# First head group: the maximum of two key chunks as a + relu(b - a), from scores with stored key differences

## The edit

In the chunk stage, for each pair of chunks (even c, odd c + 1), the fp32 keys of head group 0 in the odd chunk minus those in the even chunk are formed, split in two bf16 parts, and stored in a new tensor kd_parts. This takes two copies on ScalarE and two passes on VectorE of 64x512 for each of the 4 pairs. The keys for the maxima of head group 0 are loaded with the odd chunks taken from the differences, by 64 transfers in place of 16. In phase 0 a step ("quad") covers two chunks of keys: TensorE makes the scores d = b - a in banks S0 and S0 + 1 and the scores a in M0 and M0 + 1; ScalarE writes relu(d), 128x1024, to SBUF; VectorE adds a and relu(d) and takes the maximum along the row in one instruction of 128x512, two for each quad. There are 32 quads over 29 slots. The 3 maxima that were done in the last chunk now come in phase 0 too. The maxima of the other three head groups are as before.

```diff
@@ -210,7 +210,21 @@
-EARLY = 3
+QUADS = MAXP // 2
+def quad_groups(jt):
+    return range(*(k * (QUADS + 1) // QUAD_SLOTS for k in (jt, jt + 1))) if jt < QUAD_SLOTS else range(0)
+QUAD_SLOTS = 29
+def quad_part(n):
+    return n // 8 % 2, n // 2 % QW, n // 16 * 2 + n % 2
...
@@ -233,8 +245,7 @@
     n = max_of_slots(phase)
-    done = EARLY if phase == 0 else 0
-    return list(range(done + sum(n[:jt]), done + sum(n[:jt + 1])))
+    return list(range(sum(n[:jt]), sum(n[:jt + 1])))
...
@@ -367,6 +371,10 @@
         xn = q_stage[:].rearrange("p b h n -> p (b h n)").bitcast(F32).rearrange("p (b w n) -> p b w n", b=2, w=QW)
+        k_even, k_diff = arena[0:HG * HD, 4608:5120], acc_sb[0:HG * HD, :]
+        kd = attn_sb[0:HG * HD, 2:4, :].rearrange("p w n -> p (w n)").bitcast(BF16).rearrange("p (t n) -> p t n", t=2)
+        quad_sum = arena[:, 4 * CQ:6 * CQ].rearrange("p (r n) -> p r n", r=2)
+        above = arena[:, 0:4 * CQ].rearrange("p (b r n) -> p b r n", b=2, r=2)
         b_raw, b_mask, b2_last = (attn_sb[:, i, :] for i in range(3))
...
@@ -473,6 +481,18 @@
+            def load_quad_keys(half):
+                pairs = slice(half * NC // 4, (half + 1) * NC // 4)
+                for hp in range(2):
+                    for rg in range(2):
+                        for r, part in enumerate(K_MAX):
+                            at, row = 64 * rg + HD * r, (hp + 2 * rg) * HD
+                            dst = k_max[at:at + HD, hp, :].rearrange("p (j two n) -> p j two n", two=2, n=CQ)
+                            src = k_parts[part, row:row + HD, :].rearrange("p (j two n) -> p j two n", two=2, n=CQ)
+                            diff = kd_parts[part, row:row + HD, :].rearrange("p (j n) -> p j n", n=CQ)
+                            sp.dma_start(dst[:, pairs, 0, :], src[:, pairs, 0, :]).then_inc(d_km_half[half], 16)
+                            sp.dma_start(dst[:, pairs, 1, :], diff[:, pairs, :]).then_inc(d_km_half[half], 16)
             def load_q_max(hg):
...
@@ -508,19 +528,22 @@
                         sp.dma_start(dst.rearrange("t p n -> p t n"), parts[:, s % SPARE]).then_inc(d_parts[s % SPARE], 16)
+                if c % 2:
+                    sp.wait_ge(v_kd, c // 2 + 1)
+                    sp.dma_start(kd_parts[:, :, c // 2 * CQ:(c // 2 + 1) * CQ].rearrange("t p n -> p t n"), kd).then_inc(d_kd, 16)
                 sp.wait_ge(a_vt, 2 * c + 2)
...
                         sp.wait_ge(d_parts[b], 16 * stored(split_of[c, False, 0], b))
-                    for hp in range(2):
-                        load_k_max(0, hp, range(0, NC // 2), d_km_half[0])
+                    sp.wait_ge(d_kd, 16 * NC // 4)
+                    load_quad_keys(0)
                     load_q_max(0)
...
                 sp.wait_ge(d_parts[b], 16 * stored(len(SPLITS), b))
-            for hp in range(2):
-                load_k_max(0, hp, range(NC // 2, NC), d_km_half[1])
+            sp.wait_ge(d_kd, 16 * NC // 2)
+            load_quad_keys(1)
             sp.wait_ge(t_xT, NC)
...
@@ -717,22 +740,16 @@
                 bank = max_bank(hg, i)
-                if hg == 0:
-                    after(pe, v_mx, i if i < EARLY else i - 1)
+                jt, at = slot_of_max(hg, i)
+                if at == 2:
+                    pe.wait_ge(a_exp, ((hg - 1) * NK + jt + 1) * HG)
                 else:
-                    jt, at = slot_of_max(hg, i)
-                    if at == 2:
-                        pe.wait_ge(a_exp, ((hg - 1) * NK + jt + 1) * HG)
-                    else:
-                        pe.wait_ge(v_mx, hg * MAXP + i)
-                    if i == 0:
-                        pe.wait_ge(v_mp, 4 * hg)
-                        after(pe, v_o, hg - 1)
+                    pe.wait_ge(v_mx, hg * MAXP + i)
+                if i == 0:
+                    pe.wait_ge(v_mp, 4 * hg)
+                    after(pe, v_o, hg - 1)
                 if i % (MAXP // 2) == 0:
-                    if hg == 0:
-                        pe.wait_ge(d_km_half[i // 32], 16 * 16)
-                    else:
-                        pe.wait_ge(d_km[i // 32], 8 * 16 * hg)
+                    pe.wait_ge(d_km[i // 32], 8 * 16 * hg)
                 if i == 0:
...
@@ -741,6 +758,33 @@
+            def quad_matmuls(n, odd, bank):
+                hp, w, j = quad_part(n)
+                ch = 2 * j + odd
+                for rg in range(2):
+                    r = slice(64 * rg, 64 * rg + MROWS)
+                    ins = mm(ps[:, bank + rg, :], q_max[r, 0, hp, w * P:w * P + P], k_max[r, hp, ch * CQ:ch * CQ + CQ],
+                             start=True, stop=True)
+                return ins
+            def quad_differences(n):
+                after(pe, a_above, n)
+                if n == 0:
+                    pe.wait_ge(d_qm[0], 16 * 16)
+                if n % (QUADS // 2) == 0:
+                    pe.wait_ge(d_km_half[n // (QUADS // 2)], 32 * 16)
+                quad_matmuls(n, 1, S0).then_inc(t_mdiff, 1)
+            def quad_scores(n):
+                after(pe, v_mx, 2 * n)
+                quad_matmuls(n, 0, M0).then_inc(t_mx, 2)
+            def quad_group(n):
+                if n < QUADS:
+                    quad_differences(n)
+                if n:
+                    quad_scores(n - 1)
             def max_transposed(hg):
...
@@ -750,6 +794,7 @@
                 if h == 0 and jt == 0:
+                    pe.wait_ge(a_above, QUADS)
                     pe.wait_ge(d_q[hg % 2], Q_DMAS * (hg // 2 + 1))
...
@@ -993,6 +1038,9 @@
                 after(pe, v_rest, before_in_bank(s))
+                if t == 0:
+                    after(pe, a_even, (c + 1) // 2)
+                    after(pe, v_diff, (c + 1) // 2 if q else c // 2)
                 at = (0 if q else D) + t * P
...
@@ -1062,9 +1103,12 @@
                 else:
-                    maxima_taken(1)
+                    groups = list(quad_groups(jt))
+                    for n in groups[:1]:
+                        quad_group(n)
                     take(local_steps, [0, 1])
-                    maxima_taken(1)
+                    for n in groups[1:]:
+                        quad_group(n)
                     take(local_steps, [2, 3])
...
@@ -1249,6 +1293,24 @@
+            def even_keys(c):
+                after(act, v_diff, c // 2)
+                if c == 0:
+                    act.wait_ge(v_gate, 1)
+                copy(k_even, ps[0:HG * HD, split_bank(split_of[c, False, 0]), :]).then_inc(a_even, 1)
+            def difference_part(c):
+                act.wait_ge(v_diff, c // 2 + 1)
+                if c == 1:
+                    act.wait_ge(v_lng, 1)
+                after(act, d_kd, 16 * (c // 2))
+                copy(kd[:, 0, :], k_diff).then_inc(a_kd, 1)
+            def quad_above(n):
+                act.wait_ge(t_mdiff, n + 1)
+                after(act, v_mx, 2 * (n - 1))
+                nc.scalar.activation(above[:, n % 2], ps[:, S0:S0 + 2, :], ACT.Relu).then_inc(a_above, 1)
             def second_part(s):
...
@@ -1267,8 +1329,12 @@
                 first_part(split_of[c, False, 0])
+                if c % 2 == 0:
+                    even_keys(c)
                 take(first, [0, 1])
                 second_part(split_of[c, False, 0])
+                if c % 2:
+                    difference_part(c)
                 values_copied(c, 0)
...
@@ -1303,7 +1369,13 @@
                 else:
-                    take(local_steps)
+                    groups = [n for n in quad_groups(jt) if n < QUADS]
+                    for n in groups[:1]:
+                        quad_above(n)
+                    take(local_steps, [0, 1])
+                    for n in groups[1:]:
+                        quad_above(n)
+                    take(local_steps, [2, 3])
                 if phase == NHG and jt == 0:
...
@@ -1375,8 +1447,20 @@
                 dve.wait_ge(a_p1, s + 1)
+                c, q, t = SPLITS[s]
+                if c % 2 == 0 and t == 0:
+                    dve.wait_ge(a_even, c // 2 + 1)
                 v.scalar_tensor_tensor(rest[:, s % 2], ps[:, split_bank(s), :], QSCALE if SPLITS[s][1] else 1.0, parts[:, s % SPARE, 0, :],
                                        ALU.mult, ALU.subtract).then_inc(v_rest, 1)
+            def key_differences(c):
+                dve.wait_ge(a_even, c // 2 + 1)
+                after(dve, v_kd, c // 2)
+                v.tensor_tensor(k_diff, ps[0:HG * HD, split_bank(split_of[c, False, 0]), :], k_even, ALU.subtract).then_inc(v_diff, 1)
+            def difference_rest(c):
+                dve.wait_ge(a_kd, c // 2 + 1)
+                v.tensor_tensor(kd[:, 1, :], k_diff, kd[:, 0, :], ALU.subtract).then_inc(v_kd, 1)
...
@@ -1398,9 +1482,18 @@
+            def quad_reduced(n, rg):
+                hp, w, j = quad_part(n)
+                dve.wait_ge(t_mx, 2 * n + 2)
+                dve.wait_ge(a_above, n + 1)
+                row = rg * HG * QW // 2 + hp * QW + w
```

(40 more changed lines are left out.)

## The program it belongs to

```python
xn = _layernorm(x, axis=-1)
x = x + _L0_attn_ref(xn, ...) + _L0_ffn_ref(xn, ...)

# _L0_attn_ref: b = 1, n = 4096, h = 16 heads, d = 16
qkv = jnp.einsum('bnk,ok->bno', x, g_qkv * qkv_weight)
qkv = qkv.reshape(b, n, 3, h, d)
q, k, v = (jnp.transpose(qkv[:, :, i], (0, 2, 1, 3)) for i in range(3))
dots = jnp.einsum('bhid,bhjd->bhij', q, k) * scale
attn = jax.nn.softmax(dots, axis=-1)
out = jnp.einsum('bhij,bhjd->bhid', attn, v)
out = jnp.einsum('bnk,ok->bno', out, g_w * out_weight) + g_b * out_bias

# _L0_ffn_ref: 2 layers over 2 sequences of 2048 tokens, 8 heads of 64, windows of 128
h = shift_token(x); q, k, v = jnp.split(h @ wqkv, 3, axis=-1)
q, k = rotary_xpos(l2norm(q) * qs, l2norm(k) * ksc)
x = x + local_attention(q, k, v) @ wo
h = layer_norm(shift_token(x)) @ w1 + b1
a, g = jnp.split(h, 2, axis=-1)
x = x + (a * gelu(g)) @ w2 + b2
```

## Baseline

| | before |
|---|---|
| time, median of 3 runs | 868.93 us (868.62 to 873.02) |
| profiled execution: its own time | 872.15 us |
| its span, slowest core (core 2) | 870.3 us |
| TensorE matmul busy | 746.8 us (86%) |
| VectorE busy | 509.0 us (58%) |
| ScalarE busy | 480.5 us (55%) |
| GpSimd busy | 155.6 us (18%) |
| mean granted TensorE clock, core 2 | 0.943 |
| chunk stage | 0 to about 118 us |
| phase 0 | about 118 to 247 us |

### Its profile

One profiled execution on the slowest core, in us unless ns is written; L12 is line 12 of the kernel. 1 busy time (PEld: TensorE's weight loads), 2 busy tenths in 40 slices (PEclk: granted clock), 3 DMA queues, 4 the chain that ended last, 5 costly groups with the idle time before them and its releaser, 6 DMA issues.

```text
span 870.3 us, 10982 instructions; the slowest of 8 cores (856.6 to 870.3 us)
## 1 busy us (share of the span) xinstructions
PE 746.8 (86%) x3882; PEld 314.9 (36%) x3882; DVE 509.0 (58%) x846; ACT 480.5 (55%) x1006; POOL 155.6 (18%) x172
## 2 busy tenths in 40 slices
PE   3797969786879888999879888889997989899988
PEld 2454635432444321334423223222333432333434
DVE  6674567769864658875454776656777553421201
ACT  1554633131444545776563555576764564889682
POOL 2112253023220024111002121241120002411000
PEclk9998987797798999999999999999999998999999
DMA  8686577400330110536524030662312010430000
GB/s 197 183 228 178 159 192 141 78 1 8 53 62 1 28 21 5 135 47 100 104 64 81 1 61 1 85 117 48 49 22 29 12 26 12 87 49 2 1 0 25
DMA packets 37085, 58.60 MB, mean 67 GB/s; under 512 B 6375, under 2 KB 25191, under 8 KB 35747
## 3 DMA queue, kind: packets, MB, share of 16 engines
q1 hardware_dynamic: 31798, 43.87, 26.0%
q0 software_dynamic: 2064, 10.88, 4.4%
q10 hardware_dynamic: 3168, 3.15, 1.4%
HBM read 46.03 MB, written 11.80 MB: 66 GB/s over the span
## 4 chain that ended last, share of the span: by engine, by line
PE 61%; DVE 18%; ACT 10%; issue 6%; DMA 2%; SPq 2%; POOL 1%; ACTq 0%; DVEq 0%; POOLq 0%
PE ps L776 12%; PE ps L764 10%; DVE maxima L1398 10%; PE ps L740 7%; PE ps L930 7%; PE ps L828 6%; ACT arena L1124 4%; PE ps L943 3%; PE ps L865 2%; PE ps L898 2%; PE ps L889 2%; PE ps L877 2%; DMA k_stage<-in_x 2%; PE ps L998 1%; PE ps L861 1%
## 5 line engine op out<-in xcount | busy, mean ns | idle before, releaser
L1398 DVE TENSOR_REDUCE maxima<-ps 128x2 f32<-128x1024 f32 x256 | 310.4, 1222 | 155.5 <-PE ps L740 154.7
L1124 ACT ACTIVATE arena<-ps 128x512 f32<-128x512 f32 x512 | 276.3, 599 | 166.6 <-PE ps L764 165.0
L764 PE MATMUL ps<-q_stage,k_stage 99*128 99x512 bf16 x512 | 162.1, 393 | 23.5 <-ACT arena L1124 13.7
L776 PE MATMUL ps<-arena,v_stage 128*32 128x512 f32 x1024 | 141.5, 626 | 0.0
L740 PE MATMUL ps<-k_max,q_max 64*128 64x512 bf16 x512 | 105.2, 410 | 42.0 <-DVE maxima L1398 31.6
L764 PEld LDWEIGHTS ps<-q_stage,k_stage 99*128 99x128 bf16 x512 | 35.6, 97 | 176.5 <-ACT arena L1124 93.9
L639 POOL TENSOR_TENSOR arena<-arena,tab 128x256 f32<-128x256 f32 x48 | 35.1, 760 | 320.7 <-issue 185.3
L828 PE MATMUL ps<-wqkv,xT 128*128 128x512 f32 x148 | 77.2, 648 | 6.7 <-issue 2.0
L740 PEld LDWEIGHTS ps<-k_max,q_max 64*128 64x128 bf16 x512 | 24.8, 94 | 137.6 <-DVE maxima L1398 82.5
L678 POOL TENSOR_TENSOR e_sb<-e_sb,rsum 128x512 f32<-128x512 f32 x38 | 39.4, 1038 | 170.9 <-DVE rsum L1490 170.9
L930 PE MATMUL ps<-e_sb,w 128*128 128x256 f32 (+3 forms) x240 | 61.4, 400 | 2.0 <-ACT e_sb L1180 2.0
(11 more groups left out here) (148 smaller groups left out, 730.5 us busy)
## 6 DMA issues: line engine op xcount, KB each, us to landing
k_stage<-k_parts SPq DMA_DIRECT2D x96, 128.0 KB, 5.3
k_parts<-k_stage SPq DMA_DIRECT2D x16, 384.0 KB, 4.8
k_max<-k_parts SPq DMA_DIRECT2D x48, 128.0 KB, 5.8
v_in<-v_tiles SPq DMA_DIRECT2D x16, 256.0 KB, 6.0
k_stage<-in_x ACTq DMA_DIRECT2D x6, 512.0 KB, 6.4
wqkv<-in_wqkv POOLq DMA_DIRECT2D x2, 1536.0 KB, 11.5
w<-in_w POOLq DMA_DIRECT2D x2, 1364.0 KB, 10.1
v_tiles<-v_in SPq DMA_DIRECT2D x4, 512.0 KB, 6.1
```

The lines of the kernel that those rows point to most:

```text
L764: mm(ps[:, score_bank(hg, jt, h), :], k_stage[0:KALL, k % RING, h, at:at + P], q_stage[0:KALL, hg % 2, h, :], start=True, stop=True).then_ ...
L776: ins = mm(ps[VE * h:VE * h + VE, ACC, :], v_stage[:, k % 2, jt % KQT, VE * h:VE * h + VE], probs[:, e % PROBS, :], start=(jt == 0), stop= ...
L1124: nc.scalar.activation(probs[:, e % PROBS, :], ps[:, score_bank(hg, jt, h), :], ACT.Exp).then_inc(a_exp, 1)
L1398: v.tensor_reduce(maxima[:].rearrange("p (r x) c -> p r x c", r=2)[:, :, hp * QW + w, ch:ch + 1], ps[:, bank:bank + 2, :], AX.X, ALU.max). ...
```

## Forecast, written ahead of the run

TensorE and VectorE were taken to share the limit from 124 to 247 us. From 868.9 us, minus 9.5 (chain), minus 3 (queues and clock), plus 4.5 (relus and key copies) gave 861 us, range 853 to 870 us.

## Measured

The kernel now needs 2.1% more time.

| | before | after |
|---|---|---|
| median time | 868.95 us | 887.75 us (885.29 to 896.74) |
| ratio, 95% interval | | 1.0212 [1.0139, 1.0285] |
| span of the profiled execution, core 2 | 870.3 us | 886.2 us |
| VectorE busy | 509.0 us | 486.4 us |
| ScalarE busy | 480.5 us | 515.1 us |

The kernel became 18.8 us slower. The last two lines, read core by core from the traces, say where: 4.3 us are lost before phase 0 and 13.5 us in it, 17.8 us in all. They rest on one profiled execution of each kernel, and the one before was itself 3.2 us above its median.

A forecast was written before the change was run, and what follows sets the result against it.

The forecast's parts named there:

- What a fused pass costs: Phase 0 maxima on VectorE: 0.69 us per fused pass against 1.217 us per reduction, so VectorE sheds 34 us.
- The strongest rival named in the forecast: Fused pass over two fp32 operands takes 1 us or more, VectorE sheds almost nothing, kernel 874 us; slower had chance 0.16.
- The relus ahead of the exponentials: ScalarE, phase 0: 32 relus of 1.02 us ahead of the local branch's exponentials, a loss of about 2.5 us.
- The clock: TensorE's clock falls less where it no longer idles; with shorter queues ahead of local row maxima, a 3 us gain.
- 9.5 us from the chain's share of the reductions: VectorE's maxima held 21.9 us of the chain from 95 to 250 us; shrinking to 12.4 gains 9.5 us.
- The chunk stage: Key copies in the chunk stage's chain between TensorE, ScalarE and VectorE, a loss of about 2 us.

## Looking back

### Why the prediction was wrong

The forecast was a gain of 8 us; the kernel lost 18.8 us. The main cause is the place of the relu in ScalarE's program: it stands ahead of the exponentials of the local branch in every slot. With the relu moved behind them, and nothing else changed, the kernel took 872.97 instead of 887.75 us; with the relu in its old place but over half its columns (0.60 instead of 1.02 us) it took 879.38 us, and in the second part of phase 0 each slot became 0.43 us shorter for a relu shorter by 0.42 us. So the loop is: TensorE makes the local scores, the value products and then the difference scores; ScalarE waits for the latter, spends 1.02 us on the relu, and only then on the exponentials for which TensorE waits before the next local scores.

Point by point:

- **What a fused pass costs: right, but for a part left out.** It was put at 0.69 us, like a pass that reads PSUM and SBUF, and took 0.688 us. To it comes a read-out of the maximum of 0.08 us, 5.2 us for the 64, and three maxima moved from the chunk stage into phase 0, so that VectorE was busy in phase 0 for some 26 us less (71 instead of 98 us) and not for 34 us less. The strongest rival named in the forecast, a pass of 1 us or more, did not occur. A slowdown came, but not by this way.
- **The relus ahead of the exponentials: the mechanism was named, the size was wrong, and this is the step that failed.** 2.5 us was allowed; moving the relus gave 14.8 us. The reasoning was that ScalarE was idle for two thirds of the time, so most relus would fall into idle time. But idle time has a place: ScalarE was idle because it waited for the row maxima, and the relu was put just ahead of the instruction that ends this wait. TensorE's wait for these exponentials in phase 0 grew from 2.4 to 3.1 us before to 10.7 to 11.4 us, and fell to 2.7 to 3.9 us when the relus were moved. The slots went from about 3.05 to 3.97 us. The Trainium skill states the rule in "PSUM — Partial Sum Buffer", section "Engine vs sequencer instructions": ScalarE's queue is strictly first in, first out. The trace agrees: the row maximum was ready at 238.47 us, and the exponential began at 239.61 us, behind the relu.
- **The clock: wrong sign.** A gain was expected because TensorE would idle less. It idled more, for 33.3 us of phase 0 on the mean of the cores where it had idled for 22.8 us, and its mean clock there fell from 0.84 to 0.80. The first stretch of local scores shows it most: granted clocks of 0.58 to 0.74 over the 8 cores, and 0.78 to 1.00 with the relu moved. On one core 160 matmuls were busy for 17.12 us at 0.93, and 148 for 22.89 us at 0.58. With the relu moved the clock of phase 0 was 0.88 and the matmuls took 4.8 us less than in the kernel before, so a gain by the clock was there to be had, and the order of ScalarE's program lost it. Of the 13.9 us by which the order of ScalarE's program lengthened phase 0, somewhat over half is this clock (matmuls busy for 7.8 us longer) and the rest is waiting (6.2 us); why a clock spell lasts longer in the one order stays open. The Trainium skill, "TensorE: Matmul & The Clock Gate", section "What's actually happening", gives two levels, 1.2 and 2.4 GHz. The trace agrees: in steps of 2 us nearly all are granted 0.50 or 1.00 of full speed, so a mean between the two means time spent at both.
- **9.5 us from the chain's share of the reductions: not there.** The share of VectorE in the chain was shortened in proportion. With the relu behind the exponentials, the odd chunks loaded as plain keys by wide transfers and no differences formed, phase 0 lasted 115.7 us on the mean of the cores, the same as the 115.8 us before, and the kernel took 0.9982 of the time before (0.9966 to 0.9997). TensorE's waits for VectorE's maxima hardly changed, 9.8 to 10.0 us where they had been 10.5 us: VectorE had less to do, but TensorE still waited for it about as often (10 times, 9 before) and as long. Where VectorE had been full, for 26.98 of 27.80 us, the stretch took 27.40 us with the relu behind, and GpSimd's rotary products and TensorE's projections stood in the chain in VectorE's place. In the slots with local scores a loop needs 3.34 us, more than the 3.05 us that VectorE needed before: on ScalarE exponentials, relu and the copy of the transposed probabilities, then TensorE's value products and the copy of their result ahead of the next exponentials. The change also has one pair of banks for each kind of score where two pairs took turns; what this costs was not tested.
- **The chunk stage: too small.** 2 us was allowed for the key differences; leaving out their copies, passes, store and waits gave 4.5 us by the ratios to the kernel before, and phase 0 then began 5.2 us earlier. I first held the 64 small transfers on SyncE's queue for this cause, because ScalarE waited 7.92 us for a store behind them. Loading with 32 wide transfers gave 2.1 us, and moving 16 other transfers out of the way 1.7 us, neither clear of noise, while phase 0 began within 0.6 us of the old time. Behind that wait stood VectorE's small passes beside GpSimd's products, with passes of 0.68 us taking 1.74 us; that these hold up the stage is read from the trace and was not tested.

In figures: the order is 14.8 us, forming the differences 4.5 us, and the narrow loads 1.0 us (872.97 against 872.00, not clear of noise). What is left with all three taken back is no gain for the typical core: the slowest core was 0.8 us faster (867.30 against 868.14), but the mean span of the 8 cores was 861.9 us against 861.4 us. What part of the 4.5 us is the collision with GpSimd and what part the new waits between ScalarE and VectorE in the other chunks stays open: no run took these apart.

### What to carry to other kernels

An engine that is busy for a third of a stretch does not take work for free: look at what its idle time waits for and what stands behind the new instruction in its order. Put new work behind the instruction that other engines wait for, and price work put ahead of it at its full length once for every turn of the loop; here the clock about doubled that price. A share of the chain of waits is no estimate of what a faster engine gives: look for the engine that stands in the chain next, and for waits that depend on the order of instructions and not on how full the engine is. A long wait that a trace shows is not yet a cost: remove it in a run before it gets into the sum.

### What the hardware showed beyond that

- VectorE and GpSimd slow each other when both work from SBUF. A VectorE pass with two SBUF inputs, 128x512, took 0.68 us alone and 1.74 us beside GpSimd's products, and two of GpSimd's took 4.07 us, where one takes 1.04 us in the kernel before. The kernel before has it too: a pass of 128x1024 that takes 1.21 us alone took 2.05 us there. The fused pass, which reads PSUM and SBUF, took 0.688 us on average and 0.693 us at most. The Trainium skill says in "GPSIMD Engine Reference", section "Specifications", that the SBUF interfaces are shared and that VectorE instructions with two SBUF inputs contend; the trace agrees.
- The fused add and maximum appears as two instructions, the pass of 0.688 us and a read of the accumulator of 0.08 us for each.
- SyncE issued most transfers at one in 0.42 to 0.47 us, whether of 16 KB or of 32 KB, and some took up to 1.45 us; 64 in a row held its queue for 34 us (81.2 to 115.4 us), 0.53 us each.
